# A two-layer transformer kernel on one core: work moved between units of the attention's loop, and the order of its last rounds written out

**Profiler page.** One profiled execution on the slowest core, in us unless ns is written; L12 is line 12 of the kernel. 1 busy time (PEld: TensorE's weight loads), 2 busy tenths in 40 slices (PEclk: granted clock), 3 DMA queues, 4 the chain that ended last, 5 costly groups with the idle time before them and its releaser, 6 DMA issues. The chain is left out here.

```text
span 1093.8 us, 25117 instructions
## 1 busy us (share of the span) xinstructions
PE 894.7 (82%) x8732; PEld 530.0 (48%) x8732; DVE 765.0 (70%) x1499; ACT 675.9 (62%) x1174; POOL 538.3 (49%) x616
## 2 busy tenths in 40 slices
PE   4766779999966799999999999999999997734920
PEld 3443334444432456655665566556655664414710
DVE  5889787888841566777778677768776877445526
ACT  5786956667733467766776677667766775501610
POOL 2443480000035557566856775677567653414750
PEclk9878999999988899999999999999999998855975
DMA  9973020000009011001110111011001000044659
GB/s 304 366 234 106 1 77 1 0 0 0 1 17 335 26 36 35 27 21 46 36 35 19 44 34 34 19 44 34 24 30 44 26 22 13 12 143 148 210 234 382
DMA packets 56496, 87.97 MB, mean 80 GB/s; under 512 B 7152, under 2 KB 29680, under 8 KB 55408
## 3 DMA queue, kind: packets, MB, share of 16 engines
q1 hardware_dynamic: 50288, 70.35, 19.0%
q0 software_dynamic: 3840, 12.59, 3.4%
q10 hardware_dynamic: 2304, 4.20, 1.0%
HBM read 59.06 MB, written 27.79 MB: 79 GB/s over the span
## 5 line engine op out<-in xcount | busy, mean ns | idle before, releaser
L1037 POOL TENSOR_TENSOR sm<-sm,mx 128x512 f32<-128x512 f32 x128 | 130.4, 1040 | 128.8 <-DVE mx L1237 128.8
L1111 ACT ACTIVATE pT<-bank 128x512 f32<-128x512 f32 x256 | 139.9, 603 | 40.6 <-PE bank L1384 34.3
L1232 DVE TENSOR_TENSOR sm<-bank,amask 128x512 f32<-128x512 f32 x128 | 82.4, 685 | 45.6 <-PE bank L1370 44.9
L1242 DVE TENSOR_REDUCE mxa<-bank 128x4 f32<-128x512 f32 x128 | 82.1, 683 | 15.6 <-PE bank L1370 15.0
L649 POOL TENSOR_TENSOR rr<-sc,root 128x1 f32<-128x1 f32 x16 | 8.8, 551 | 163.0 <-DVE sc L751 163.0
L1105 ACT ACTIVATE sm<-sm 128x512 f32<-128x512 f32 x128 | 77.7, 638 | 10.6 <-POOL sm L1037 10.2
L1413 PE MATMUL bank<-pT,vaug 128*32 128x128 f32 x2048 | 83.3, 281 | 0.0
L262 PE MATMUL bank<-attn_w,xTp 128*128 128x512 f16 x192 | 75.0, 390 | 10.1 <-ACT qkf L1122 7.5
L1237 DVE TENSOR_REDUCE mx<-sm 128x4 f32<-128x512 f32 x128 | 81.2, 677 | 0.0
L1400 PE MATMUL bank<-ident_f,sm 128*128 128x128 f32 x512 | 72.6, 283 | 8.5 <-ACT sm L1105 8.1
L263 PE MATMUL bank<-attn_w,xTp 128*128 128x512 f16 x192 | 74.4, 387 | 0.0
(11 more groups left out here) (298 smaller groups left out, 2370.2 us busy)
## 6 DMA issues: line engine op xcount, KB each, us to landing
yrows<-oad SPq DMA_DIRECT2D x32, 256.0 KB, 2.9
attn_w<-yrows SPq DMA_DIRECT2D x16, 512.0 KB, 8.6
w_raw<-experts_dram SPq DMA_DIRECT2D x16, 288.0 KB, 2.9
wsplit<-w_two SPq DMA_DIRECT2D x16, 288.0 KB, 2.1
w_all<-wsplit SPq DMA_DIRECT2D x2, 2304.0 KB, 12.3
x<-x_dram SPq DMA_DIRECT2D x16, 256.0 KB, 8.7
ctxT<-ctxT_dram SPq DMA_DIRECT2D x16, 256.0 KB, 6.1
raw<-ffn_gate_dram SPq DMA_DIRECT2D x4, 1024.0 KB, 9.6
```

Source lines behind the costliest of these rows:

```text
L1037: nc.gpsimd.tensor_tensor(sm4[n % 4][:], sm4[n % 4][:], bc(mx4[n % 4][:].rearrange("p (h a) -> p h a", a=1), [P, 4, P]), ALU.subtract).the ...
L1111: nc.scalar.activation(pT[n % 4][:].rearrange("p h q -> p (h q)"), bank[BP[n % 2]][:], ACT.Copy if n < 8 else ACT.Exp).then_inc(t_out, 1)
L1232: nc.vector.tensor_tensor(sm4[n % 4][:], bank[BS[n % 2]][:].rearrange("p (h k) -> p h k", h=4), bc(amask[b.p][:].rearrange("p (a k) -> p a ...
L1242: nc.vector.tensor_reduce(mxa[:, e, 4 * u:4 * u + 4], bank[BS[e]][:].rearrange("p (h k) -> p h k", h=4), AX, ALU.max)\
```

**Starting point.**

| what | value |
| --- | --- |
| median of 3 runs | 1091.02 us (1087.83 to 1092.33) |
| the profiled execution | 1095.58 us, of it the span 1093.8 us |
| TensorE busy | 894.7 us, 82% |
| VectorE busy | 765.0 us, 70% |
| ScalarE busy | 675.9 us, 62% |
| GpSimd busy | 538.3 us, 49% |
| last router matmul of the attention | begins at 970.83 us |

**Reference program.**

```python
def _L1_xattn_ref(hidden_states, attention_mask, adapter, Wq, Wk, Wv, Wo, gate):
    ...
    q = q * cos + _rotate_half(q) * sin
    k = k * cos + _rotate_half(k) * sin
    scores = jnp.einsum('bhqd,bhkd->bhqk', q, k) * inv_sqrt_d
    scores = scores + attention_mask
    ...
    w = jax.nn.softmax(scores.astype(jnp.float32), axis=-1).astype(q.dtype)
    attn_output = jnp.einsum('bhqk,bhkd->bhqd', w, v)
    ...
    a_scores = jnp.einsum('bhqd,bhkd->bhqk', q, a_k) * inv_sqrt_d
    a_scores = jnp.tanh(gate) * jax.nn.softmax(a_scores.astype(jnp.float32), axis=-1).astype(q.dtype)
    attn_output = attn_output + jnp.einsum('bhqk,bhkd->bhqd', a_scores, a_v)
    ...
    return attn_output @ Wo
...
    x = x + _L1_xattn_ref(_layernorm(x, axis=-1), mask_Bx1xSxS_fk0, ctx_2048, ...)
    x = x + _L1_ffn_ref(_layernorm(x, axis=-1), L1_ffn_gate_w, L1_ffn_w1, L1_ffn_w2, L1_ffn_w3)
```

**Patch.** In the loop: on VectorE the normalisation of the following batch goes from unit 0 to unit 2 and the low half of the queries from unit 3 to unit 2, ahead of the adapter keys' low half; on ScalarE the high half of the following batch's rows goes from unit 1 to unit 2, that of the queries from unit 3 to unit 2, and one copy of the turned queries from the end of unit 4 to unit 5, behind the exponentials. Rounds 17 to 20 are no longer made by the loop's function: each engine has its own list. There the last batch's groups are taken in the order own 0, 1, adapter 8, 9, own 2, 3, adapter 10, 11, own 4, 5, adapter 12, 13, 14, 15, own 6, 7 (`place`), its values go to bank 4 for the own groups and bank 5 for the adapter's, two at a time, and its results are turned back in the two banks of the scores.

```diff
-                run_steps(pe, 5, step, large=True, begin=1)
+                run_steps(pe, 5, step, large=True, begin=1, end=LAST)
...
+            LAST = B + 1
+            bI, bJ, bK, bL = (Batch(None, B - 4 + n) for n in range(4))
+            place = {}
+            for n, m in enumerate((0, 4, 1, 5, 2, 6, 7, 3)):
+                place[2 * m], place[2 * m + 1] = 2 * n, 2 * n + 1
...
             def _(act):
                 def step(at):
...
-                        if u == 1 and following:
-                            high_x(act, following)
...
                         if u == 2 and b0:
+                            high(b0, 0, rot[0][:], q_rot, tq_done, q_hi)
                             high(b0, 2, bank[BGEN[1]][:].rearrange("p (h d) -> p h d", d=HD), ak_done, ta_done, ak_hi)
-                        if u == 3 and b0:
-                            high(b0, 0, rot[0][:], q_rot, tq_done, q_hi)
+                        if u == 2 and following:
+                            high_x(act, following)
...
                         if u == 5 and b0:
+                            copy_stack(b0, 0, tq_done)
                             high(b0, 1, rot[1][:], k_rot, tk_done, k_hi)
...
-                        if u == 4 and b0:
-                            copy_stack(b0, 0, tq_done)
...
             def _(dve):
                 def step(at):
...
-                        if u == 0 and following:
+                        if u == 2 and following:
                             b = following
                             if b.i is None and b.off == 2:
                                 dve.wait_ge(p3_rstd, 1)
                             normalise(dve, b)
+                        if u == 2 and b0:
+                            low(b0, 0, rot[0][:], q_hi, tq_done, q_lo)
...
-                        if u == 3 and b0:
-                            low(b0, 0, rot[0][:], q_hi, tq_done, q_lo)
...
+                self_max(bL, 1)
+                norm(bK, 1)
+                copy_rows(bI, g1)
+                self_max(bL, 2, place)
+                norm(bK, 2)
+                norm(bK, 3)
+                self_max(bL, 3, place)
+                residual(bJ, g1)
+                row_stats(bJ)
+                low_out(bK)
+                rows_x(bJ)
+                ln.start(bL)
+                norm(bL, 0, 0, BS[0])
+                norm(bL, 2, 1, BS[1])
+                norm(bL, 3, 2, BS[1])
+                norm(bL, 1, 3, BS[0])
+                residual(bK, g0)
+                row_stats(bK)
+                low_out(bL)
+                copy_rows(bJ, g1)
+                rows_x(bK)
+                residual(bL, g0)
+                row_stats(bL)
+                copy_rows(bK, g1)
+                rows_x(bL)
+                copy_rows(bL, g1)
...
+                turn_pair(bL, 0)
+                pe.wait_ge(mT_out, bL.at(1, 1))
+                turn_rows(bI, g1)
+                scores(bL, 6)
+                pe.wait_ge(o_out, bK.at(4, 3))
+                read_pair(bL, 0)
+                pe.wait_ge(norm_done, bK.at(4, 2))
+                turn_back(bK, 2, g0)
+                turned_scores(bL, 4, place[8])
+                route_logits(bI, g1)
+                pe.wait_ge(o_out, bK.at(4, 4))
+                read_pair(bL, 4)
+                turn_pair(bL, 1)
+                scores(bL, 7)
+                pe.wait_ge(norm_done, bK.at(4, 3))
+                turn_back(bK, 3, g0)
+                read_pair(bL, 1)
+                turned_scores(bL, 5, place[10])
+                pe.wait_ge(otr_hi, bJ.at(1, 1))
+                pe.wait_ge(lg_out, bI.at(1, 1))
+                project(g1, oTp, 3, wo_done)
+                read_pair(bL, 5)
+                turn_pair(bL, 2)
+                turned_scores(bL, 6, place[12])
+                pe.wait_ge(o_out, bL.at(4, 1))
+                read_pair(bL, 2)
+                turn_out(bK, g0)
+                pe.wait_ge(o_out, bL.at(4, 2))
+                read_pair(bL, 6)
+                turned_scores(bL, 7, place[14])
+                pe.wait_ge(s_free, bL.at(8, 8))
+                turn_back(bL, 0, BS[0], 0)
+                turn_back(bL, 2, BS[1], 1)
+                turn_pair(bL, 3)
+                read_pair(bL, 7)
+                read_pair(bL, 3)
+                pe.wait_ge(norm_done, bL.at(4, 2))
+                turn_back(bL, 3, BS[1], 2)
+                turn_back(bL, 1, BS[0], 3)
+                pe.wait_ge(otr_hi, bK.at(1, 1))
+                pe.wait_ge(otr_lo, bK.at(1, 1))
+                project(g0, oTp, 3, wo_done)
+                pe.wait_ge(p3_x, bK.at(1, 1))
+                turn_out(bL, g0)
+                turn_rows(bJ, g1)
+                pe.wait_ge(otr_hi, bL.at(1, 1))
+                pe.wait_ge(otr_lo, bL.at(1, 1))
+                project(g0, oTp, 3, wo_done)
+                route_logits(bJ, g1)
+                pe.wait_ge(lg_out, bJ.at(1, 1))
+                turn_rows(bK, g1)
+                route_logits(bK, g1)
+                pe.wait_ge(lg_out, bK.at(1, 1))
+                turn_rows(bL, g1)
+                route_logits(bL, g1)
```

More of the change, by code:

```diff
@@ L79, in settle, with run_steps @@
     eng.wait_ge(sem, 1)
-def run_steps(eng, lag, step, stages=(), between=None, large=False, begin=0):
+def run_steps(eng, lag, step, stages=(), between=None, large=False, begin=0, end=None):
     def static(t):
@@ L97, in run_steps @@
     starts = [lag + 1] + [s for s in stages if lag + 1 < s < last]
-    for first, end in zip(starts, starts[1:] + [last]):
+    for first, stop in zip(starts, starts[1:] + [last]):
         if between and first in stages:
             between(stages.index(first) + 1)
-        with eng.bass.Fori(0, (end - first) // 2, engines=[eng.engine], hint_back_edge=large) as i:
+        with eng.bass.Fori(0, (stop - first) // 2, engines=[eng.engine], hint_back_edge=large) as i:
             for u in range(2):
                 staged(first, lambda k, u=u: Batch(i, first + u - k))
-    for t in range(last, B + lag):
+    for t in range(last, end or B + lag):
         staged(t, static(t))
@@ L990, in step @@
                             .then_inc(mask_in[b.p], 16)
-                run_steps(sp, 5, step)
+                run_steps(sp, 5, step, end=LAST)
+                sp.wait_ge(mT_out, bL.at(1, 1))
+                for n in range(4):
+                    row = 64 * (n // 2) + 48 + n % 2
+                    sp.dma_start(stT[bL.p][0][row:row + 1, :, :], mT[bL.p][16 * n:16 * n + 16, :]).then_inc(m_in[bL.p], 16)
+                for b in (bI, bJ, bK, bL):
+                    sp.wait_ge(p4_lo, b.at(1, 1))
+                    sp.dma_start(xrows[b.off * P:(b.off + 1) * P, :], xs[b.p][:]).then_inc(row_stored[b.p], 16)
                 for i in range(2):
@@ L1095, in _ @@
                 pool.wait_ge(tanh_done, 1)
-                run_steps(pool, 5, step, begin=1)
+                run_steps(pool, 5, step, begin=1, end=LAST)
+                gate_half(bJ, 1)
+                low_rows(bI)
+                for n in range(6):
+                    subtract(bL, n)
+                gate_half(bK, 0)
+                gate_half(bK, 1)
+                subtract(bL, 6)
+                subtract(bL, 7)
+                rstd_of(bJ)
+                gate_half(bL, 0, 2)
+                gate_half(bL, 1, 4)
+                low_rows(bJ)
+                rstd_of(bK)
+                low_rows(bK)
+                rstd_of(bL)
+                low_rows(bL)
             @block.scalar
@@ L1138, in high, with copy_max, high_rows, copy_logits @@
                         .then_inc(done, 1)
-                def copy_stack(b, j, turned):
+                def copy_max(b, src):
+                    act.wait_ge(mT_done, b.at(1, 1))
+                    wait(act, m_in[b.p], b.turn(64))
+                    nc.scalar.activation(mT[b.p][:], src, ACT.Copy).then_inc(mT_out, 1)
+                def high_rows(b):
+                    act.wait_ge(p4_xn, b.at(1, 1))
+                    wait(act, row_stored[b.p], b.turn(16))
+                    wait(act, p4_xT, b.at(1, -1))
+                    nc.scalar.activation(xs[b.p][:, 0:D], l4x[:], ACT.Copy).then_inc(p4_hi, 1)
+                def copy_logits(b, g):
+                    act.wait_ge(lg_done, b.at(1, 1))
+                    nc.scalar.activation(logits[:, bass.ds(b.at(1), 1), :].rearrange("p a e -> p (a e)"),
+                                         bank[g][:, 0:E], ACT.Copy).then_inc(lg_out, 1)
+                def high_out(b):
+                    act.wait_ge(otr_done, b.at(1, 1))
+                    wait(act, wo_done, b.at(1))
+                    nc.scalar.activation(oTp[0][:].rearrange("p k t -> p (k t)"), bank[BGEN[0]][:], ACT.Copy)\
+                        .then_inc(otr_hi, 1)
+                def copy_stack(b, j, turned, g=None):
                     half = (0, 1, 0)[j]
+                    g = BGEN[0 if j == 1 else 1] if g is None else g
                     act.wait_ge(turned, b.at(2, half + 1))
@@ L1155, in step @@
                         if u == 6 and b1:
```

(168 more changed lines are left out.)

110 lines of the change are left out of this document (49 added, 61 removed).

**Estimate beforehand.** TensorE was taken to bound the attention's loop but not the drain, where it idles 15.1 us. 1091.0 - 5 (loop) - 7.5 (drain) gave about 1079 us, 8 times in 10 between 1069 and 1089.

**After the run.** Change in run time: -2.3%.

The kernel takes 1065.93 us (median of 4 runs, 1065.07 to 1066.99) against 1091.13 us before: a ratio of 0.977, with a 95% interval of 0.975 to 0.979, 25 us less.

The account below looks back on a forecast made before the run.

Parts of the forecast that it names:

- 5 us gained in the loop: Attention loop: moving the following batch's normalisation behind the low output rows gains 5 us, half of 11 us of TensorE waits.
- 7.5 in the drain: Last batches' drain: adapter groups between the last batch's own groups recover 7.5 us, half of TensorE's 15.1 us idle.
- TensorE's wait for the low output rows: Loop: TensorE's key-stack turn waits 0.8 us each for these rows, in about 14 rounds, 11 us in all.
- The discount: Loop: only half of 11 us counted, as query halves ahead of probability copies may make ScalarE wait for GpSimd's rotation.
- the granted clock of 0.91 and 0.76: Drain, between 900 and 960 us: the granted clock falls to these values; no gain was counted for it.
- The reason given for the drain: Drain: interleaved adapter groups give TensorE matmuls while VectorE, GpSimd and ScalarE make the next probabilities; 7.5 us.
- The end itself stays: Drain's end: the chain from last read of values to last router matmul keeps its 20.5 us under the new order.
- What comes before it: Drain ahead of the last read of values: the 48.6 us since 901.70 should shrink to about 41.
- The way to the other side: Loop: ScalarE, held in unit 2, passes probabilities on 0.8 us later in 14 rounds, 1095 us; slower by over 0.5%: 0.07.

**Why the prediction was wrong in size, and what the change did.**

The forecast was 1079 us, from 5 us gained in the loop and 7.5 in the drain; measured were 1065.9: the direction was right and both terms were too small. In what follows the eleven rounds are those of the loop from batch 1's turn of maxima on TensorE to batch 12's, and the drain runs from batch 14's to the last router matmul of the attention.

**What sets the outcome.** Two gains that add up. With the moves inside the loop alone the kernel took 1077.9 us against 1090.9, 13.0 less; with the written-out last rounds alone 1081.1, 9.8 less (by the trace, 12.2 us less between the same two instructions). The main cause in the loop is that VectorE makes the low half of the output rows, on which TensorE waits, before the next batch's normalisation and not behind it: with the next batch's rows moved alone the kernel was 8.5 us faster. The main cause in the drain is that TensorE's matmuls run at a higher granted clock, 8.0 of 13.3 us; the rest is idle time.

**The loop: counted half, kept whole.** The prediction took 0.8 us a round of TensorE's wait for the low output rows, 11 us in 14 rounds, and let half of it go because the query halves now stand ahead of the probabilities on ScalarE. The wait was read rightly: 7.8 us in eleven rounds before, 1.0 after, and with the next batch's rows moved alone 0.2. The discount was the step that failed: nothing came back. The eleven rounds are 9.0 us shorter, 7.9 of it idle time that went (14.6 to 6.7 us) and the rest busy time; with the rows moved alone they are 7.4 us shorter, so the query halves add to it rather than take from it. VectorE's waits for ScalarE's high halves, 27.5 us in these rounds before, are 17.2 us with the rows alone and 3.5 us with both. The early rounds, which the prediction did not tell from the loop's, give 2.4 to 3.2 us more; half of that or more is busy time, at a granted clock of 1.00 in place of 0.95 to 0.98, and with the rows moved alone it does not come.

**The drain: the clock was seen and not counted.** The prediction noted the granted clock of 0.91 and 0.76 there, and then counted only idle time, half of it, 7.5 us; the clock it put at nothing. That is the step that failed in this term. Of the 13.3 us that the drain is shorter, 8.0 are the same 708 matmuls at a clock of 0.96 in place of 0.85, and only 5.3, less than the 7.5 counted, are idle time. That the clock is a cause and no companion was shown with the old order: 52 matmuls of no use, put into its waits, held the clock at 1.00 and made the drain 7.5 us shorter and the kernel 5.7 us faster, though no result came from them. The clock has two levels, 1.2 and 2.4 GHz: a 128x512 matmul takes 0.63 us at one and 0.38 at the other. Before, it first fell after waits of 1.65 and 1.88 us close together. The Trainium skill, in "TensorE: Matmul & The Clock Gate", Part 1, has it that "the default state is throttled, and activity releases the throttle"; the trace agrees as far as it goes, since activity of no use kept the clock at 1.00 where it had been 0.85.

**The reason given for the drain was wrong.** The prediction said that the adapter groups between the last batch's own groups keep TensorE in work. With that alternation undone and the rest of the written-out order kept, the kernel took 1066.0 us, as fast as with it. What counts is where the rest stands. Putting the output turn and projection of the batch before the last back between the adapter groups made this order's drain 5.7 us longer (71.4 against 65.7) and the kernel 1074.0 us, against 1093.1 for the kernel before beside it. 4.5 of the 5.7 us were busy time at a lower clock: it fell to half after a wait of 1.76 us ahead of the projection, and again after one of 2.99 us at the end, where TensorE had had that projection to do.

**"The end itself stays" was wrong too.** The chain behind the last values was to keep its 20.5 us. In the old order at full clock it took 17.1 us, in the new one at most 18.2. What comes before it was to shrink from 48.6 to about 41 us, and shrank to about 38.

**The way to the other side** that was named, ScalarE passing the probabilities on 0.8 us later in every round, did not happen: the rounds became 0.8 us shorter each. TensorE waited 2.6 us for ScalarE's exponentials in the eleven rounds before, still 2.6 with the rows moved alone, and not at all with the query halves moved too.

**What stays open.** At full clock the old order's drain is 70.8 us; that of the written-out order without alternation is 65.7, at 0.98. Which pieces of the order make these 5 us was not isolated: the one piece put back moved the clock along with the waits. The query halves were not run alone, and their share, 4.5 us by subtraction of runs made at different times, is known only to some 4 us. Nor was VectorE's half of the row moves run apart from ScalarE's: that VectorE's counts is read from its timeline, where the normalisation is gone from ahead of the low output rows.

**What to carry to other kernels.**

Where a stage runs at a reduced granted clock, price its busy time too: an order that spreads the waits thin can be worth more through the clock than through the idle time it removes, and a few matmuls of no use in the longest waits show how much, in one run. Keep independent work, such as an earlier batch's projection, for the place where TensorE would wait longest in one piece. In a loop bound by one engine, look at what stands, in the program order of the engine it waits for, ahead of the awaited instruction; moving work that is not urgent behind it returned nearly the whole wait (7.8 to 0.2 us in eleven rounds).

**What the runs showed of the hardware that was not expected.**

The clock fell to its lower level without any long pause: in the drain before, after single waits of 1.65 and 1.88 us among matmuls; in the new order a wait of 1.54 us and one of 1.14 us at a distance of 5 us went by at full clock (1.00 from 884 to 920 us). The length of a single wait does not decide it: with the written-out drain alone, the same turn of probabilities came after a wait of 1.51 us and took 1.97 us at half clock, where after the change it came after 1.54 us and took 1.18.

```profile
902.90 1.97 PE L1542 MATMUL bank<-ident_f,sm 128*128 128x128 f32 x8 [1.51 <-ACT sm L1136]
...
889.28 1.18 PE L1540 MATMUL bank<-ident_f,sm 128*128 128x128 f32 x8 [1.54 <-ACT sm L1136]
```

And VectorE's instructions are not of one length: the same normalisation of 128x512 took 1387 ns in the median of 16 before and 829 ns after the move. The traces show what it goes with. All eight traces together have 256 of these instructions, normalisations and router's rows. The 36 that began while no GpSimd instruction was under way took 0.54 to 0.55 us. The 216 that began with more than 0.25 us of a GpSimd instruction still to run ended 0.28 to 0.29 us after that instruction's end, whatever its length; the four others took 0.54. So most of the normalisation's 1.49 us went by while GpSimd's rotation ran, and when the normalisation left, the router's rows came under the rotation in its place. That GpSimd holds VectorE up is read from these times; no run moved GpSimd's work.
